# Row maxima split after their transposition, first norm and half casts moved to ScalarE, and a re-ordered start and end, in a layer of attention and a gated network

### What does this kernel compute?

```python
y = x @ W.T + b for q, k, v                       # D = 128, 16 heads of 8, x is (32, 256, 128)
scores = q @ k.T / sqrt(8)                        # per head, 256 x 256
decay = where(j > i, 0.0, -(i - j))
attn = softmax(where(j > i, -inf, scores) + decay)
x = layernorm(x + (attn @ v) @ Wo.T + bo)
h = silu((x @ w1.T) * s1) * ((x @ w2.T) * s2)     # 128 -> 512, weights in {-8, 0, 8}
h = gelu((h @ h1.T) * t1)                         # 512 -> 512, erf form
h = gelu((h @ h2.T) * t2)                         # 512 -> 512
x = layernorm(x + (h @ w3.T) * s3)                # 512 -> 128
```

### What does the change do?

- The maxima are transposed as they are (16 rows in place of 32, two buffers m32) and negated and split behind it, on 16 partitions ("mTc", "mTl"); two DMAs each send them. The step "max" is gone.
- The casts "ghi" go from VectorE to ScalarE.
- The first norm's "lnnorm" goes from GpSimd to ScalarE, as an activation with scale and bias; GpSimd's "rstd" has two more small operations for the bias.
- In the FILL lists the maxima of pair 1 ("s1", "smax1") use the FB banks, one head at a time, and stand beside pair 0's exponentials. Pair 0's projections use three banks, its stacks are sent in halves, and the load of wv comes later.
- For the last pair the gate units use the four score banks, the gated products lie in pt, and their parts in a free pair of stacks.
- All lists are re-ordered.

```diff
+    ("qq", 0), ("qk", 0), ("qv", 0), ("qq", 1), ("s", 0, 0, 0), ("s", 0, 1, 0), ("s", 0, 2, 0), ("s", 0, 3, 0),
+    ("s", 0, 4, 0), ("s", 0, 5, 0), ("qk", 1), ("s", 0, 6, 0), ("s", 0, 7, 0), ("s", 1, 0, 0), ("s", 1, 1, 0),
+    ("qv", 1), ("s", 1, 2, 0), ("s", 1, 3, 0), ("s1", 0, 0, 0, 1), ("s", 1, 4, 0), ("s1", 0, 0, 1, 1),
+    ("s", 1, 5, 0), ("mT", 0, 0), ("s1", 0, 1, 0, 1), ("s", 1, 6, 0), ("s", 1, 7, 0), ("s1", 0, 1, 1, 1),
+    ("s1", 0, 2, 0, 1), ("st", 0, 0, 0), ("s1", 0, 2, 1, 1), ("mT", 1, 0), ("s1", 0, 3, 0, 1), ("st", 0, 1, 0),
+    ("st", 0, 2, 0), ("s1", 0, 3, 1, 1), ("s1", 0, 4, 0, 1), ("s1", 0, 4, 1, 1), ("st", 0, 3, 0),
+    ("s1", 0, 5, 0, 1), ("st", 0, 4, 0), ("st", 0, 5, 0), ("s1", 0, 5, 1, 1), ("st", 0, 6, 0), ("st", 0, 7, 0),
+    ("st", 1, 0, 0), ("s1", 0, 6, 0, 1), ("st", 1, 1, 0), ("s1", 0, 6, 1, 1), ("pv", 0, 0, 0), ("pv", 0, 1, 0),
+    ("s1", 0, 7, 0, 1), ("st", 1, 2, 0), ("s1", 0, 7, 1, 1), ("pv", 0, 2, 0), ("pv", 0, 3, 0),
+    ("s1", 1, 0, 0, 1), ("st", 1, 3, 0), ("st", 1, 4, 0), ("mT", 0, 1), ("s1", 1, 0, 1, 1), ("pv", 1, 0, 0),
+    ("s1", 1, 1, 0, 1), ("st", 1, 5, 0), ("s1", 1, 1, 1, 1), ("st", 1, 6, 0), ("atr", 0, 0), ("st", 1, 7, 0),
...
 PE_ORDER = [
-    ("s", 0, 0, 0), ("pv", 1, 1, -1), ("pv", 1, 2, -1), ("s", 0, 1, 0), ("s", 0, 2, 0), ("pv", 1, 3, -1),
-    ("atT", 0, -1), ("h", 1, 0, -2), ("s", 0, 3, 0), ("s", 0, 4, 0), ("h", 1, 1, -2), ("s", 0, 5, 0),
-    ("atr", 1, -1), ("h", 1, 2, -2), ("s", 0, 6, 0), ("s", 0, 7, 0), ("atT", 1, -1), ("h", 1, 3, -2),
-    ("wo", -1), ("s", 1, 0, 0), ("s", 1, 1, 0), ("h", 2, 0, -2), ("s", 1, 2, 0), ("h", 2, 1, -2),
-    ("s", 1, 3, 0), ("mT", 0, 0), ("h", 2, 2, -2), ("s", 1, 4, 0), ("s", 1, 5, 0), ("x1t", -1), ("h", 2, 3, -2),
-    ("s", 1, 6, 0), ("w3h", -2), ("s", 1, 7, 0), ("st", 0, 0, 0), ("qq", 1), ("g", 0, -1), ("w3l", -2),
-    ("st", 0, 1, 0), ("st", 0, 2, 0), ("qk", 1), ("u", 0, -1), ("st", 0, 3, 0), ("st", 0, 4, 0),
-    ("pv", 0, 0, 0), ("g", 1, -1), ("mT", 1, 0), ("u", 1, -1), ("st", 0, 5, 0), ("st", 0, 6, 0), ("zt", 2, -2),
-    ("g", 2, -1), ("pv", 0, 1, 0), ("st", 0, 7, 0), ("st", 1, 0, 0), ("pv", 0, 2, 0), ("st", 1, 1, 0),
-    ("g", 3, -1), ("u", 2, -1), ("st", 1, 2, 0), ("st", 1, 3, 0), ("qv", 1), ("st", 1, 4, 0), ("pv", 0, 3, 0),
...
+    ("s", 0, 0, 0), ("pv", 1, 1, -1), ("pv", 1, 2, -1), ("s", 0, 1, 0), ("s", 0, 2, 0), ("atT", 0, -1),
+    ("pv", 1, 3, -1), ("h", 1, 0, -2), ("s", 0, 3, 0), ("s", 0, 4, 0), ("atr", 1, -1), ("h", 1, 1, -2),
+    ("s", 0, 5, 0), ("atT", 1, -1), ("h", 1, 2, -2), ("s", 0, 6, 0), ("s", 0, 7, 0), ("h", 1, 3, -2),
+    ("wo", -1), ("s", 1, 0, 0), ("s", 1, 1, 0), ("h", 2, 0, -2), ("mT", 0, 0), ("h", 2, 1, -2), ("s", 1, 2, 0),
+    ("s", 1, 3, 0), ("h", 2, 2, -2), ("s", 1, 4, 0), ("x1t", -1), ("s", 1, 5, 0), ("h", 2, 3, -2),
+    ("s", 1, 6, 0), ("s", 1, 7, 0), ("qq", 1), ("w3h", -2), ("w3l", -2), ("st", 0, 0, 0), ("st", 0, 1, 0),
+    ("g", 0, -1), ("u", 0, -1), ("qk", 1), ("st", 0, 2, 0), ("st", 0, 3, 0), ("pv", 0, 0, 0), ("g", 1, -1),
+    ("mT", 1, 0), ("st", 0, 4, 0), ("st", 0, 5, 0), ("u", 1, -1), ("zt", 2, -2), ("st", 0, 6, 0), ("g", 2, -1),
+    ("st", 0, 7, 0), ("pv", 0, 1, 0), ("pv", 0, 2, 0), ("st", 1, 0, 0), ("st", 1, 1, 0), ("u", 2, -1),
+    ("g", 3, -1), ("qv", 1), ("st", 1, 2, 0), ("st", 1, 3, 0), ("pv", 0, 3, 0), ("u", 3, -1), ("st", 1, 4, 0),
...
 ACT_ORDER = [
-    ("hhi", 1, 2, -2), ("attT", 1, -1), ("gelu", 1, 3, -2), ("hhi", 1, 3, -2), ("gelu", 2, 0, -2),
-    ("hhi", 2, 0, -2), ("gelu", 2, 1, -2), ("gelu", 2, 2, -2), ("hhi", 2, 1, -2), ("hhi", 2, 2, -2),
-    ("x1hi", -1), ("x1c", -1), ("gelu", 2, 3, -2), ("hhi", 2, 3, -2), ("exp", 0, 0, 0), ("qhi", 0, 1),
-    ("tanh", 0, -1), ("exp", 0, 1, 0), ("exp", 0, 2, 0), ("qhi", 1, 1), ("exp", 0, 3, 0), ("exp", 0, 4, 0),
-    ("tanh", 1, -1), ("exp", 0, 5, 0), ("exp", 0, 6, 0), ("tanh", 2, -1), ("exp", 0, 7, 0), ("exp", 1, 0, 0),
-    ("exp", 1, 1, 0), ("tanh", 3, -1), ("exp", 1, 2, 0), ("exp", 1, 3, 0), ("exp", 1, 4, 0),
-    ("table", "exp", 0), ("exp", 1, 5, 0), ("exp", 1, 6, 0), ("exp", 1, 7, 0), ("attT", 0, 0), ("araw", 1, 0),
-    ("gelu", 1, 0, -1), ("hhi", 1, 0, -1), ("gelu", 1, 1, -1), ("hhi", 1, 1, -1), ("table", "gelu", 0),
-    ("gelu", 1, 2, -1),
+    ("gelu", 2, 0, -2), ("hhi", 2, 0, -2), ("gelu", 2, 1, -2), ("lnnorm", 1, -1), ("gelu", 2, 2, -2),
+    ("hhi", 2, 1, -2), ("hhi", 2, 2, -2), ("x1hi", -1), ("x1c", -1), ("gelu", 2, 3, -2), ("hhi", 2, 3, -2),
+    ("qhi", 0, 1), ("exp", 0, 0, 0), ("exp", 0, 1, 0), ("tanh", 0, -1), ("qhi", 1, 1), ("exp", 0, 2, 0),
+    ("exp", 0, 3, 0), ("tanh", 1, -1), ("exp", 0, 4, 0), ("exp", 0, 5, 0), ("exp", 0, 6, 0),
+    ("table", "exp", 0), ("tanh", 2, -1), ("exp", 0, 7, 0), ("ghi", 0, -1), ("ghi", 1, -1), ("exp", 1, 0, 0),
+    ("exp", 1, 1, 0), ("tanh", 3, -1), ("exp", 1, 2, 0), ("exp", 1, 3, 0), ("exp", 1, 4, 0), ("exp", 1, 5, 0),
+    ("exp", 1, 6, 0), ("exp", 1, 7, 0), ("ghi", 2, -1), ("ghi", 3, -1), ("araw", 1, 0), ("attT", 0, 0),
+    ("gelu", 1, 0, -1), ("gelu", 1, 1, -1), ("hhi", 1, 0, -1), ("hhi", 1, 1, -1), ("gelu", 1, 2, -1),
+    ("attT", 1, 0), ("hhi", 1, 2, -1), ("gelu", 1, 3, -1), ("table", "gelu", 0), ("hhi", 1, 3, -1),
...
-    ("smax", 0, 0, 0), ("ghi", 2, -2), ("ghi", 3, -2), ("smax", 0, 1, 0), ("smax", 0, 2, 0), ("smax", 0, 3, 0),
-    ("smax", 0, 4, 0), ("smax", 0, 5, 0), ("anorm", 1, -1), ("smax", 0, 6, 0), ("smax", 0, 7, 0), ("max", 0, 0),
-    ("res1", -1), ("smax", 1, 0, 0), ("smax", 1, 1, 0), ("lnstat", 1, -1), ("smax", 1, 2, 0), ("smax", 1, 3, 0),
-    ("mTc", 0, 0), ("smax", 1, 4, 0), ("smax", 1, 5, 0), ("x1lo", -1), ("smax", 1, 6, 0), ("smax", 1, 7, 0),
-    ("qlo", 0, 1), ("gate", 0, -1), ("res2", -2), ("max", 1, 0), ("gmul", 0, -1), ("qlo", 1, 1), ("ghi", 0, -1),
...
+    ("smax", 0, 0, 0), ("gmul", 3, -2), ("smax", 0, 1, 0), ("smax", 0, 2, 0), ("smax", 0, 3, 0),
+    ("anorm", 1, -1), ("smax", 0, 4, 0), ("smax", 0, 5, 0), ("smax", 0, 6, 0), ("smax", 0, 7, 0), ("res1", -1),
+    ("smax", 1, 0, 0), ("lnstat", 1, -1), ("smax", 1, 1, 0), ("mTc", 0, 0), ("mTl", 0, 0), ("smax", 1, 2, 0),
+    ("smax", 1, 3, 0), ("smax", 1, 4, 0), ("smax", 1, 5, 0), ("x1lo", -1), ("smax", 1, 6, 0), ("smax", 1, 7, 0),
+    ("qlo", 0, 1), ("res2", -2), ("gate", 0, -1), ("qlo", 1, 1), ("gmul", 0, -1), ("mTc", 1, 0), ("mTl", 1, 0),
+    ("gate", 1, -1), ("lnstat", 2, -2), ("gmul", 1, -1), ("gate", 2, -1), ("lnnorm", 2, -2), ("gmul", 2, -1),
+    ("vadd", 1), ("araw", 0, 0), ("anorm", 0, 0), ("gate", 3, -1),
...
-    ("glo", 2, -2), ("glo", 3, -2), ("hlo", 1, 0, -2), ("xbo", -1), ("hlo", 1, 1, -2), ("hlo", 1, 2, -2),
-    ("hlo", 1, 3, -2), ("rstd", 1, -1), ("lnnorm", 1, -1), ("hlo", 2, 0, -2), ("hlo", 2, 1, -2),
-    ("hlo", 2, 2, -2), ("hlo", 2, 3, -2), ("sel", 0, 0, 0), ("sel", 0, 1, 0), ("sel", 0, 2, 0),
...
+    ("glo", 3, -2), ("hlo", 1, 0, -2), ("xbo", -1), ("hlo", 1, 1, -2), ("hlo", 1, 2, -2), ("hlo", 1, 3, -2),
+    ("rstd", 1, -1), ("hlo", 2, 0, -2), ("hlo", 2, 1, -2), ("hlo", 2, 2, -2), ("hlo", 2, 3, -2),
+    ("sel", 0, 0, 0), ("sel", 0, 1, 0), ("sel", 0, 2, 0), ("sel", 0, 3, 0), ("sel", 0, 4, 0), ("sel", 0, 5, 0),
+    ("rstd", 2, -2), ("sel", 0, 6, 0), ("sel", 0, 7, 0), ("glo", 0, -1), ("glo", 1, -1), ("sel", 1, 0, 0),
+    ("sel", 1, 1, 0), ("sel", 1, 2, 0), ("sel", 1, 3, 0), ("sel", 1, 4, 0), ("sel", 1, 5, 0), ("sel", 1, 6, 0),
...
+    ("mTd", 0, 0, 0), ("mTd", 0, 1, 0), ("xload", 2), ("qstack", 1), ("mTd", 1, 0, 0), ("tload", 0),
+    ("mTd", 1, 1, 0), ("kstack", 1), ("store", -2),
...
+    ("h", 1, 1, -2), ("atT", 1, -1), ("h", 1, 2, -2), ("h", 1, 3, -2), ("wo", -1), ("h", 2, 0, -2),
+    ("h", 2, 1, -2), ("h", 2, 2, -2), ("x1t", -1), ("h", 2, 3, -2), ("g", 0, -1), ("g", 1, -1), ("u", 0, -1),
+    ("g", 2, -1), ("u", 1, -1), ("u", 2, -1), ("g", 3, -1), ("w3h", -2), ("u", 3, -1), ("w3l", -2),
...
+    ("gelu", 2, 0, -2), ("hhi", 2, 0, -2), ("lnnorm", 1, -1), ("gelu", 2, 1, -2), ("hhi", 2, 1, -2),
+    ("x1hi", -1), ("x1c", -1), ("gelu", 2, 2, -2), ("hhi", 2, 2, -2), ("tanh", 0, -1), ("gelu", 2, 3, -2),
+    ("tanh", 1, -1), ("hhi", 2, 3, -2), ("ghi", 0, -1), ("tanh", 2, -1), ("tanh", 3, -1), ("ghi", 1, -1),
+    ("ghi", 2, -1), ("ghi", 3, -1), ("gelu", 1, 0, -1), ("hhi", 1, 0, -1), ("gelu", 1, 1, -1),
...
         def h0(q):
-            return h_hi[0], h_lo[0]
+            return (qs[(LAST + 1) % 2], ks[(LAST + 1) % 2]) if q == LAST else (h_hi[0], h_lo[0])
         def gated(q, m):
-            return hf[:, m, :]
-
...
         def gate_bank(q, kind, m):
-            return FB[kind == "u"]
+            return SCORE[m % 2][kind == "u"] if q == LAST else FB[kind == "u"]
         def wait_gate_bank(eng, kind, m, q):
-            if m:
+            if q == LAST and m < 2:
+                t_free.wait(eng, q, 2 * HP - 1 + m)
+            elif q == LAST:
+                (f_gate if kind == "g" else f_dve).wait(eng, q, m - 1)
+            elif m:
                 (f_gate if kind == "g" else f_dve).wait(eng, q, m)
+            elif q == 0:
```

(152 more changed lines are left out.)

182 lines of the change are left out of this document (104 added, 78 removed), and 40 rows, old and new, of tables (DVE_FILL, PE_DRAIN, PE_FILL, PE_ORDER).

### Where does the old version spend its time?

How to read it: one execution, slowest core, us unless ns; L and a number is a source line. 1 busy time by engine, 2 the same in 40 slices (tenths; PEclk the granted TensorE clock), 3 DMA queues, 4 the chain that set the end, 5 groups by cost and what they waited for, 6 DMA issues and landing times. The chain is left out here.

```text
span 840.1 us, 18967 instructions
## 1 busy us (share of the span) xinstructions
PE 760.4 (91%) x6218; PEld 512.6 (61%) x6218; DVE 653.3 (78%) x3015; ACT 516.0 (61%) x786; POOL 536.4 (64%) x616
## 2 busy tenths in 40 slices
...
DMA packets 25635, 44.91 MB, mean 53 GB/s; under 512 B 3136, under 2 KB 4928, under 8 KB 25536
## 3 DMA queue, kind: packets, MB, share of 16 engines
...
## 5 line engine op out<-in xcount | busy, mean ns | idle before, releaser
L870 DVE CUSTOM_DVE_ANT_0 ps<-ps,causal 128x256 f32<-128x256 f32 (+1 forms) x1024 | 329.4, 394 | 69.5 <-PE ps L565 69.1
L1014 POOL TENSOR_SCALAR_AFFINE_SELECT pt<-pt 128x512 f32<-128x512 f32 x256 | 164.1, 656 | 98.0 <-ACT pt L729 95.1
L729 ACT ACTIVATE pt<-ps 128x768 f32<-128x768 f32 x256 | 195.3, 811 | 48.8 <-PE ps L588 48.3
L1052 POOL TENSOR_TENSOR hlo<-hf,hhi 128x512 fp32r<-128x512 f32 x128 | 163.4, 1286 | 95.8 <-ACT hhi L807 95.8
L799 ACT ACTIVATE hf<-ps,vec_sb 128x512 f32<-128x512 f32 x128 | 88.0, 688 | 145.6 <-PE ps L527 145.4
L521 PE MATMUL ps<-hhi,h_hi 128*128 128x512 f32 x512 | 157.5, 431 | 1.6 <-DVE sg L949 1.0
L870 DVE DVE_READ_ACCUMULATOR2_ANT m<- 128x1 f32 x1024 | 146.1, 143 | 0.0
L527 PE MATMUL ps<-hlo,h_hi 128*128 128x512 f32 x512 | 145.6, 407 | 0.5 <-POOL hlo L1052 0.3
L527 PEld LDWEIGHTS ps<-hlo,h_hi 128*128 128x128 f32 x512 | 100.6, 196 | 28.7 <-POOL hlo L1058 3.7
L605 PE MATMUL ps<-pt,vst 128*32 128x256 f32 (+1 forms) x2048 | 109.3, 338 | 0.0
L521 PEld LDWEIGHTS ps<-hhi,h_hi 128*128 128x128 f32 x512 | 90.5, 196 | 19.5 <-DVE sg L949 1.4
...
## 6 DMA issues: line engine op xcount, KB each, us to landing
...
```

The lines of the kernel that those rows point to most:

```text
L729: nc.scalar.activation(pt[u][:, c:c + 2, :], ps[:, first:last + 1, 0:3 * P], ACT.Exp).then_inc(t_free.sem, 1)
L870: part = nc.vector.tensor_tensor_reduce(ps[:, bank, cols], ps[:, bank, cols], mask, 1.0, LOWEST, ALU.add, ALU.max, m32[:, it, c + e, u:u + 1])
L1014: nc.gpsimd.affine_select(out=diag, in_=diag, compare_op=ALU.is_ge, fill=0.0, base=0, pattern=[[0, 2], [0, 2], [1, P]], channel_multiplier ...
L1052: nc.gpsimd.tensor_tensor(h_lo[layer % 2][:, m, :], hf[:, n % 4, :], h_hi[layer % 2][:, m, :].bitcast(F32), ALU.subtract).then_inc(hlo_rea ...
```

### How long did it take before?

| | before |
|---|---|
| median of 3 executions | 840.5 us (839.67 to 842.93) |
| the profiled execution | 842.08 us, span 840.1 us |
| TensorE matmul busy | 760.4 us (91%) |
| VectorE busy | 653.3 us (78%) |
| GpSimd busy | 536.4 us (64%) |
| ScalarE busy | 516.0 us (61%) |
| mean granted TensorE clock | 0.966 of full speed |

### Did it help?

Run time went down by 6.3%.

The changed kernel takes 788.59 us (787.79 to 789.55) against 841.14 us: a ratio of 0.937 (95% interval 0.935 to 0.939), 52.5 us less, and more than the range of the prediction allowed.

The account below looks back on a forecast made before the run. TensorE was taken to set the pace, with one sizeable wait in the slots, for the first norm's output. Gains of 22 + 8 + 2 = 32 us, less some 4 us for new waits, gave 812 us, between 799 and 831 us.

Parts of the forecast that it names:

- the mechanism in the slots: Slots: taking 3.2 us of GpSimd work out of the first norm's path shortens it about 1.5 us, so TensorE waits less.
- TensorE sets the pace, and the one wait of size in a slot is for the first norm's output, 1.78 us.: Slots: TensorE is busy 47.97 of every 50 us; its one sizeable wait, before the norm's transposition, is 1.78 us each.
- Nearly all of the 1.78 us goes, times 14 slots, 20 to 25 us.: Slots: a path about 1.5 us shorter and statistics one maximum earlier remove nearly all the wait, 20 to 25 us.
- The step that failed: Slots: the gain was taken as the wait's own 1.78 us times 14 slots, 22 us in the sum.
- I take off 4 us for new, smaller waits.: Whole kernel: some 4 us deducted from the 32 us gain for new, smaller waits.
- Pair 1's maxima beside pair 0's exponentials give 8 us.: Start: placing these side by side should fill TensorE and VectorE both, estimated at 8 us.
- 2 us more at the end.: End: the last gate units get banks of their own, a gain of 2 us.
- The rival, ScalarE's fixed order holding up the exponentials.: Slots: late norm delays exponentials and TensorE, another 1.78 us each, about 855 us; chance of slower by over 0.5% 0.06.
- The term that was sized at 1.2 us: Slots: ScalarE's time for the norm's last step, some 1.2 us, from 293 ns for an activation of the same shape.

### Why was the prediction wrong?

The kernel became 52.5 us faster (841.14 to 788.59 us), where about 28 us were forecast (812 us) and, at the lower end of the range (799 us), some 42 us. The direction and the mechanism in the slots were right; the price of the wait was not.

- **"TensorE sets the pace, and the one wait of size in a slot is for the first norm's output, 1.78 us."** Right. In the changed kernel that wait is nowhere in the slots, and TensorE is busy 49.8 of every 50 us there.
- **"Nearly all of the 1.78 us goes, times 14 slots, 20 to 25 us."** Right in what went, half right in its cause. The norm's last step took 1.65 us on ScalarE, not the 1.2 us taken from an activation of that shape with an immediate scale; the two small operations for the bias put it 0.44 us later, as forecast (0.46 us), 0.19 us of it because one of them runs ahead of "rstd". So the path got 1.0 us shorter and not 1.5 us, and moved alone, the norm left a wait of 0.67 us. The other parts of the change, of which the prediction counted only the earlier statistics, were as large: with them and the norm still on GpSimd the wait was 0.78 us. Which of them did it (the statistics, the dropped step of the maxima, the casts, the order) was not separated.
- **The step that failed: the wait was priced by its own length.** Behind a wait of 1.77 us TensorE had half its clock for 3.4 us in 7 of 13 slots, which made such slots 1.6 us longer (48.5 us against 46.9 us), 11 us in all. The wait itself was 23 us of these 13 slots, so they paid 34 us for it where 22 us were forecast for all 14. The mean granted clock of 0.97 in the stretch from 400 to 450 us, quoted with the prediction, told of it, and was passed over there. Six matmuls put into the wait, with nothing on the path made shorter, took all of this half clock out of the slots in the profiled execution, which fell to 827.9 us (the median of six was 834.0 us); a wait made longer, 2.3 us, with all else as changed, brought it behind 12 of 13 waits and the time to 854.9 us. Waits of 0.7 to 0.8 us, in the kernel with the norm moved alone and in the one with the norm alone put back, brought it in none of 26 slots.
- **"I take off 4 us for new, smaller waits."** None came. A slot without half clock fell by 1.96 us, 0.2 us more than the wait, since waits of about 0.15 us for a cast of the hidden layer ("hhi") went too: 13 slots x 1.96 us = 25.5 us, and the 11 us of the clock make the 36.3 us that 13 slots lost, within 1 us.
- **"Pair 1's maxima beside pair 0's exponentials give 8 us."** Pair 1's transposition came 11.8 us earlier, but not all of it is this: the same wait for the norm's output stood twice in that stretch, for pairs 0 and 1, and the norm's move alone made it 3.4 us earlier. At most 8.4 us are left, near the forecast, which had no working, so part of that is luck. That the overlap is needed is shown: with the first of these maxima moved behind pair 0's scores the kernel took 805.5 us, 17 us more. How much of the 8.4 us it gives is not. The clock was no help here: TensorE had half of it for about 58 us in the start, against 24 us before; what that cost the start no run shows.
- **"2 us more at the end."** It was 5 us. 2.2 us of them lie ahead of the last pair's transposition, where a wait of 0.9 us and half clock stood before. The other 2.8 us lie behind it; with the last pair's gate back on the two common banks, and the order that belongs to that, the kernel took 792.6 us, 4.0 us more.
- **The rival, ScalarE's fixed order holding up the exponentials.** It did not come: ScalarE went from 61% to 71% busy, and TensorE waited for it nowhere in the slots.

The main cause of the measured outcome is the removed wait of 1.78 us a slot with the half clock behind it: 34 of the 36.3 us that the 13 slots lost, and with 3.4 us in the start and 2.2 us ahead of the last pair's transposition some 40 of the 53.1 us by which the span fell. Neither way of shortening the path was needed for the clock's part: the norm moved alone took 815.4 us, all else alone 801.7 us, and either brought the wait below 0.8 us, so that all that the clock had cost the slots was gained by whichever came first.

The Trainium skill, "TensorE: Matmul & The Clock Gate", section "HAM oscillation — how this bites in real kernels", tells of a kernel in which each wait of TensorE for a DMA, of about 3 to 5 us, is followed by a cold clock, and advises to restructure so that the engine stays warm. The traces agree on the oscillation, and here shorter waits brought it, of 1.77 us and more, for another engine instead of a DMA. The same page, section "A second HAM failure mode: psum-queue depth-cycling", says that frequent micro-idles between groups of matmuls can bring the oscillation too; no run here has frequent ones in its slots, and idles of 0.67 to 0.78 us, one in a slot, brought it in none of 26.

The term that was sized at 1.2 us is in the Trainium skill as well: "ScalarE: Activation LUTs", section "What ACT_TABLE_LOAD costs", gives 186 ns + 0.833 ns an element for an activation with immediate scale and bias, which is 293 ns for 128 elements, as the trace has it, and about 93 ns more for each operand by partition, 479 ns for the norm's two; the trace has 483 ns on average. It lets activations in a row overlap by about 93 ns, which gives 0.39 us from start to start; the trace has 0.39 us too.

Left open: why the clock fell behind some of the waits of 1.77 us and not behind the others; why four of six executions of the kernel with the filled wait took about 834 us and not 828 us, two of them at a higher granted clock; and what the new loads, the halved stacks and the three banks of the projections give by themselves.
